# Moving the prefix sums of chunk states from VectorE to ScalarE and GpSimd, with full-height low query passes

## What was changed

The three chunk states of a pair leave their PSUM bank in one ScalarE copy of 128x384 into `sums`. GpSimd adds them up in place, with two additions of 128x128, between its rotations. VectorE has no part in it any more. The low passes of the queries, which took 64 rows each and used a copy of the normalised rows in the upper half (`norm_up`), become passes of 128 rows; each query reports its own end. ScalarE's four normalised tiles of the second layer norm are made in two groups, with the copy of the first pair's chunk states between them.

```diff
-    sums = [("state_sums", 3 * p + 2, 3 * NP, 0) for p in range(NP)]
+    sums = [("chunk_states_ready", p, NP, 0) for p in range(NP)]
@@ GpSimd
+            def state_sums(i, p):
+                pool.wait_ge(s_raw, NP * i + p + 1)
+                for c in range(1, NT - 1):
+                    if c > 1:
+                        pool.wait_ge(s_sum, 6 * i + 2 * p + c - 1)
+                    nc.gpsimd.tensor_tensor(sums[:, p % 2, c, :], sums[:, p % 2, c, :], sums[:, p % 2, c - 1, :], ALU.add)\
+                        .then_inc(s_sum, 1)
@@ GpSimd, body
                 rotate(i, 1, 0)
                 rotate(i, 1, 1)
+                state_sums(i, 0)
                 if has_next:
                     pool.wait_ge(s_ln1, 4 * (i + 1))
                     gather(i + 1)
                 rotate(i, 1, 2)
                 rotate(i, 1, 3)
+                state_sums(i, 1)
                 rotate(i, 2, 0)
...
                 rotate(i, 2, 2)
                 rotate(i, 2, 3)
+                state_sums(i, 2)
                 rsqrt_gn(i, 1)
@@ ScalarE
-                nc.scalar.activation(norm_up[R:P, :], bank_of("norm_t_ready", 0)[0:R, :], ACT.Copy)
...
+            def chunk_states_evac(i, p):
+                if p == 2:
+                    act.wait_ge(s_sumT, NP * i + 1)
+                elif later(i):
+                    act.wait_ge(s_sumT, NP * i - (0 if p == 0 else 1))
+                act.wait_ge(s_kv, NP * i + p + 1)
+                nc.scalar.activation(sums[:, p % 2, :, :].rearrange("p c f -> p (c f)"),
+                                     bank_of("chunk_states_ready", p)[:, 0:(NT - 1) * P], ACT.Copy).then_inc(s_raw, 1)
@@ ScalarE, body
                 keys_evac(i, 0)
                 if has_back:
-                    x2_norm(b)
+                    x2_norm(b, (0, 1))
+                chunk_states_evac(i, 0)
+                if has_back:
+                    x2_norm(b, (2, 3))
                 gate_tanh(i, 0)
                 state_evac(i, 0)
                 if has_back:
                     x2_evac(b)
                 swap_halves(i, 1, 0)
                 att_evac(i, 0)
+                chunk_states_evac(i, 1)
                 swap_halves(i, 1, 1)
...
                 swap_halves(i, 2, 0)
                 att_evac(i, 1)
+                chunk_states_evac(i, 2)
                 swap_halves(i, 2, 1)
@@ TensorE
+                else:
+                    at = slice(p * PC + e * DK, p * PC + (e + 1) * DK)
+                    mm(o[:, :], w_hi[:, at], norm_t[:, :], start=True, stop=False)
+                    last = mm(o[:, :], w_lo[:, at], norm_t[:, :], start=False, stop=True)
                 last.then_inc(s_proj, 1)
-            def project_queries(i, p, turn=0):
-                at = [slice(p * PC + e * DK, p * PC + (e + 1) * DK) for e in (2, 3)]
-                o = []
-                for j in range(2):
-                    o.append(take(pe, i - turn, "rotary_products", NE * p + 2 + j))
-                    mm(o[j][:, :], w_hi[:, at[j]], norm_t[:, :], start=True, stop=False)
-                mm(o[0][:, :], w_lo[0:R, at[0]], norm_t[0:R, :], start=False, stop=True)
-                mm(o[1][:, :], w_lo[R:P, at[1]], norm_up[R:P, :], start=False, stop=True).then_inc(s_proj, 2)
...
-                pe.wait_ge(s_sum, 9 * i + 3 * p + 3)
+                pe.wait_ge(s_sum, 6 * i + 2 * p + 2)
@@ VectorE
-            def state_sums(i, p):
-                dve.wait_ge(s_kv, NP * i + p + 1)
...
-                V.tensor_copy(sums[:, p % 2, 0, :], src[:, 0:P]).then_inc(s_sum, 1)
-                for c in range(1, NT - 1):
-                    dve.wait_ge(s_sum, 9 * i + 3 * p + c)
-                    V.tensor_tensor(sums[:, p % 2, c, :], src[:, c * P:(c + 1) * P], sums[:, p % 2, c - 1, :], ALU.add)\
-                        .then_inc(s_sum, 1)
@@ VectorE, body
                 rotary(i, 1, 1)
-                state_sums(i, 0)
                 mask(i, 0)
...
                 rotary(i, 1, 2)
-                state_sums(i, 1)
                 rotary(i, 1, 3)
...
                 channel_statistics(i, 1)
-                state_sums(i, 2)
                 rotary(i, 2, 3)
```

More of the change, by code:

```diff
@@ L143, in build @@
         norm_t = sb("norm_t", [P, T], f32r)
-        norm_up = sb("norm_up", [P, T], f32r)
         gram = sb("gram", [P, 2, R], f32r)
@@ L230, in build @@
         s_kv = sem("kv_products")
+        s_raw = sem("chunk_states_ready")
         s_sum = sem("state_sums")
@@ L264, in build @@
         by_name = {"rotary_products": s_rotm, "v_ready": s_v, "gate_ready": s_gate, "k_t_ready": s_t,
-                   "state_sums": s_sum, "state_ready": s_state, "probs_ready": s_prob, "att_ready": s_att,
+                   "chunk_states_ready": s_raw, "state_ready": s_state, "probs_ready": s_prob, "att_ready": s_att,
                    "emb_t_ready": s_embt, "ln1_steps": s_ln1, "norm_t_ready": s_normt,
@@ L653, in h2_class_rows, with x2_norm @@
                 nc.scalar.activation(h2_cls[:, :], hb[0][0:NCLS, 0:D], ACT.Copy).then_inc(s_h2c, 1)
[L655 to L660, removed]
+            def x2_norm(b, tiles=range(NT)):
+                if 0 in tiles:
+                    if later(b):
+                        act.wait_ge(s_xc, 16 * b)
+                        act.wait_ge(s_x2T, 2 * b)
+                    act.wait_ge(s_ln2, 10 * b + 10)
+                for t in tiles:
                     nc.scalar.activation(x2[:, t, :], hb[t // 2][:, (t % 2) * D:(t % 2 + 1) * D], ACT.Identity,
@@ L823, in project @@
                 o = take(pe, i - turn, "rotary_products", NE * p + e)
[L824 to L829, removed]
-                last.then_inc(s_proj, 1)
-            def project_queries(i, p, turn=0):
-                at = [slice(p * PC + e * DK, p * PC + (e + 1) * DK) for e in (2, 3)]
-                o = []
-                for j in range(2):
-                    o.append(take(pe, i - turn, "rotary_products", NE * p + 2 + j))
-                    mm(o[j][:, :], w_hi[:, at[j]], norm_t[:, :], start=True, stop=False)
-                mm(o[0][:, :], w_lo[0:R, at[0]], norm_t[0:R, :], start=False, stop=True)
-                mm(o[1][:, :], w_lo[R:P, at[1]], norm_up[R:P, :], start=False, stop=True).then_inc(s_proj, 2)
+                if e < 2:
+                    keys = slice(p * PC, p * PC + KC)
+                    for k in range(2):
+                        tok = norm_t[:, (2 * e + k) * P:(2 * e + k + 1) * P]
+                        part = o[:, k * KC:(k + 1) * KC]
+                        mm(part, tok, w_hi[:, keys], start=True, stop=False)
+                        last = mm(part, tok, w_lo[:, keys], start=False, stop=True)
+                else:
+                    at = slice(p * PC + e * DK, p * PC + (e + 1) * DK)
+                    mm(o[:, :], w_hi[:, at], norm_t[:, :], start=True, stop=False)
+                    last = mm(o[:, :], w_lo[:, at], norm_t[:, :], start=False, stop=True)
+                last.then_inc(s_proj, 1)
             def project_v(i, t, turn=0):
@@ L878, in key_values @@
                     pe.wait_ge(s_v, NT * (i + 1))
-                o = take(pe, i, "state_sums", 3 * p + 2)
+                o = take(pe, i, "chunk_states_ready", p)
                 for c in range(NT - 1):
@@ L984, in body @@
                     turn_x2(b)
-                project_queries(i, 1)
+                project(i, 1, 2)
+                project(i, 1, 3)
                 outputs(i, 0)
@@ L1010, in body @@
                     hidden(b, 4)
-                project_queries(i, 2)
+                project(i, 2, 2)
+                project(i, 2, 3)
                 outputs(i, 1)
@@ L1032, in body @@
                 if has_next:
-                    project_queries(i + 1, 0, NEXT)
+                    project(i + 1, 0, 2, NEXT)
+                    project(i + 1, 0, 3, NEXT)
                 if has_back:
@@ L1079, in _ @@
             pe.wait_ge(s_tab, FILLS * NP)
-            for e in range(2):
+            for e in range(NE):
                 project(0, 0, e, NEXT)
-            project_queries(0, 0, NEXT)
             project_v(0, 0, NEXT)
```

## The program it belongs to

```python
h = einsum('bsr,dr->bsd', embed_table[ids], proj_up)        # 32 x 512 x 192
Q = xpos((ln(h) @ Wq).reshape(B, T, 6, 128), +1)
K = xpos((ln(h) @ Wk).reshape(B, T, 6, 128), -1)
V = (ln(h) @ Wv).reshape(B, T, 6, 64)
scores = einsum('bihd,bjhd->bhij', Q, K) * 128 ** -0.5 * decay_mask
out = einsum('bhij,bjhv->bihv', scores, V)
h = h + (groupnorm(out) * silu(ln(h) @ Wg)) @ Wo
h = h + ffn(ln(h))          # 192 -> 768 -> 192, gelu; 6 routed rows per sequence
```

## The kernel as it stood

| | |
|---|---|
| Time, median of 3 runs | 1672.32 us (1672.03 to 1673.65) |
| Time of the profiled execution | 1667.54 us, span 1665.7 us |
| Busy, share of the span | TensorE 1603.8 us (96%), VectorE 1360.0 us (82%), ScalarE 903.4 us (54%), GpSimd 736.6 us (44%) |
| The chain of work that ended last | PE 85%, DVE 8%, issue 3%, ACT 3% |
| Busy time in 52 us of the loop (780 to 832 us) | PE 51.38, DVE 44.50, ACT 29.68, POOL 23.96 us |
| ScalarE copy of 128x384 from PSUM (v, L598) | 489 ns mean |
| VectorE sums of one pair (L1224, L1227 twice) | medians of 280, 291 and 291 ns |
| Five full-height passes of one hidden chunk (L954 three times, L956 twice) | 802.15 to 803.36 us |
| Granted TensorE clock | 0.991 of full speed over the span |

### Its profile

The page is one execution under the profiler, slowest core; times in us unless marked ns, Lnnn a source line. Parts: engine busy times, 40 slices in busy tenths (PEclk is TensorE's granted clock), DMA queues, the critical chain, the costliest instruction groups (busy, mean ns, idle before and its releaser), DMA issues.

```text
span 1665.7 us, 38503 instructions
## 1 busy us (share of the span) xinstructions
PE 1603.8 (96%) x12676; PEld 1423.5 (85%) x12676; DVE 1360.0 (82%) x3105; ACT 903.4 (54%) x1650; POOL 736.6 (44%) x678
## 2 busy tenths in 40 slices
PE   6889999999999999999999999999999999999988
PEld 3778888888888888889888888888888888888877
DVE  4788888888888888888888888888888888888852
ACT  4455555655555565555555655556555555565533
POOL 2444444544444444444454444445444444444310
PEclk9899999999999999999999999999999999999999
DMA  8000000000000000000000000000000000000042
GB/s 225 4 5 13 13 10 12 8 10 11 13 13 10 13 8 8 13 13 12 10 8 13 8 13 13 10 12 8 9 12 13 13 10 8 13 8 13 10 140 72
DMA packets 45092, 34.40 MB, mean 21 GB/s; under 512 B 10320, under 2 KB 40976, under 8 KB 44880
## 3 DMA queue, kind: packets, MB, share of 16 engines
q1 hardware_dynamic: 40976, 29.94, 6.5%
q0 software_dynamic: 4096, 4.20, 1.1%
HBM read 21.24 MB, written 12.88 MB: 20 GB/s over the span
## 4 chain that ended last, share of the span: by engine, by line
PE 85%; DVE 8%; issue 3%; ACT 3%; DMA 1%; POOL 0%; ACTq 0%; DVEq 0%; POOLq 0%
PE resid L966 16%; PE ring L902 11%; PE resid L933 7%; PE ring L954 6%; PE ring L914 6%; PE ring L918 4%; PE ring L956 4%; PE ring L871 4%; PE ring L883 3%; PE ring L838 3%; PE ring L828 3%; PE ring L839 2%; PE ring L829 2%; PE ring L944 2%; DVE rot_c L1206 2%
## 5 line engine op out<-in xcount | busy, mean ns | idle before, releaser
L515 POOL TENSOR_TENSOR q_t<-rot_c,rot_s 128x512 f32<-128x512 f32 x192 | 245.2, 1278 | 273.2 <-DVE rot_s L1207 273.1
L515 POOL TENSOR_TENSOR kr<-rot_c,rot_s 128x512 f32<-128x512 f32 x192 | 243.7, 1276 | 223.7 <-DVE rot_s L1202 223.6
L966 PE MATMUL resid<-fc,hid 128*128 128x192 f32 x1536 | 274.2, 331 | 0.0
L966 PEld LDWEIGHTS resid<-fc,hid 128*128 128x128 f32 x1536 | 247.0, 190 | 12.6 <-issue 12.5
L676 ACT ACTIVATE hid<-ring,fc_b 128x512 f32<-128x512 f32 x192 | 132.0, 688 | 150.1 <-PE ring L956 146.3
L902 PE MATMUL ring<-q_t,k_t 128*128 128x128 f32 x1536 | 190.5, 277 | 0.0
L902 PEld LDWEIGHTS ring<-q_t,k_t 128*128 128x128 f32 x1536 | 179.3, 192 | 5.8 <-issue 5.5
L954 PE MATMUL ring<-x_t,fc_hi 128*128 128x512 f32 x576 | 177.6, 417 | 1.4 <-DVE x_t L1297 1.4
L616 ACT ACTIVATE k_t<-ring 128x512 f32<-128x512 f32 x192 | 104.6, 598 | 124.1 <-PE ring L871 124.0
L598 ACT ACTIVATE v<-ring 128x384 f32<-128x384 f32 x128 | 59.3, 489 | 189.5 <-PE ring L846 189.4
L1207 DVE TENSOR_TENSOR rot_s<-rot_s,sin_q 128x512 f32<-128x512 f32 x192 | 153.6, 800 | 0.0
(11 more groups left out here) (160 smaller groups left out, 3470.7 us busy)
## 6 DMA issues: line engine op xcount, KB each, us to landing
out<-res SPq DMA_DIRECT2D x32, 192.0 KB, 2.0
out<-res SPq DMA_DIRECT2D x32, 96.0 KB
out<-res SPq DMA_DIRECT2D x32, 91.5 KB
emb<-in_table,ids POOLq DMA_INDIRECT x128, 2.4
sin_q<-in_sin_t SPq DMA_DIRECT2D x6, 256.0 KB, 7.2
sin_k<-in_sin_t SPq DMA_DIRECT2D x3, 512.0 KB, 6.8
sin_k<-in_ain_t SPq DMA_DIRECT2D x4, 384.0 KB, 5.0
sin_q<-in_ain_t SPq DMA_DIRECT2D x4, 384.0 KB, 6.5
```

Source lines behind the costliest of these rows:

```text
L515: nc.gpsimd.tensor_tensor(o, rot_c[:, n % 3, :], rot_s[:, n % 3, :], ALU.add).then_inc(s_rot, 1)
L966: last = mm(hb[t // 2][:, (t % 2) * D:(t % 2 + 1) * D], hid[:, m, t * P:(t + 1) * P], fc2[:, m, :], start=False, stop=m == NF - 1, skip_gr ...
```

## A guess before measuring

TensorE was taken as the bound, every wait of it paid in full: 0.8 plus 0.6 us over 31 sequences, 43 us, less 4 for query passes, on 1672 gave about 1711 us, range 1685 to 1728.

## On the chip

Run time went up by 2.6%.

The changed kernel takes 1715.72 us (median of 4 runs, 1715.09 to 1716.44) against 1672.17 us for the kernel before beside it: a ratio of 1.0262, 95% interval 1.0248 to 1.0275. It is 43.5 us slower.

The account below looks back on a forecast made before the run.

Parts of the forecast that it names:

- The sum: Whole kernel: 0.8 plus 0.6 us over 31 sequences, 43 us more, less 4, on 1672: about 1711 us.
- First pair: GpSimd's sums come behind its two key rotations, so TensorE's transposes start near 835.9: 0.8 us of new wait.
- Second pair: ScalarE's copy ahead of the second query's half swap delays rotary and rotation 0.5 us; head moments come 0.6 us later.
- Third pair: Last pair of chunk states: 7 us lie between products and transposes, so no loss.
- Query passes: Low query passes at full height: 0.97 against 1.01 us, 0.04 us in favour, 96 times, 4 us off.
- The bound: TensorE is busy 51.4 of the 52 us of a sequence, so at most 0.6 us a sequence can be won.
- The way to the other side: Adds come in time, lighter VectorE removes the 0.58 us wait before head moments (18 us): 1650 us; chance of faster 0.10.

## Afterwards

### Why the prediction was right in its time, and where its steps were not

**Main cause.** The kernel got 43.5 us slower (1672.2 to 1715.7) because work that had lain in VectorE's slack became work that TensorE, busy 96% of the time, waits for: GpSimd's two additions per pair (0.99 us) stand behind its rotations, and one ScalarE copy (0.49 us) stands ahead of a half swap. TensorE's waits for the sums went from nothing to 48.7 us, while its old wait of 20.3 us before the head moments vanished behind them. With the additions left out and the copy moved behind the swap the kernel took 1668.9 us.

**The sum.** Forecast 1711 us, 4.7 short. By the turn of one sequence the forecast was 0.8 us for the first pair, 0.6 for the second and 0.12 back from the query passes; measured were 0.90, 0.58 and 0.11, and a turn grew from 49.02 to 50.40 us.

**First pair: right.** It was forecast that the sums would come behind the two key rotations and TensorE would wait 0.8 us more. It starts the transposes 0.85 us later, the next step 0.90. With only the additions moved between the rotations this loss was 0.00. An addition took 0.46 us, not the estimated 0.4.

**Second pair: right in size, one wait on the way not seen.** Forecast: the copy delays swap, rotary and rotation by 0.5 us, the transposes of the sums come 1.3 us later, and the head moments only 0.6, as their old wait of 0.58 us is used up. Measured, beyond the 0.94 us that TensorE was late by then: the transposes 1.36 us later, the head moments 0.67, the step behind them 0.58. But 0.41 of the 1.36 falls earlier, at a gate product that reuses the PSUM bank of the late query product and so waits for VectorE's rotary; the prediction did not follow the ring of banks there. With only the copy moved behind the swap, this delay fell from 0.41 to 0.12 us, a turn got 0.28 us shorter and the kernel took 1707.7 us.

**Third pair: right.** It was forecast that 7 us between the products and their transposes leave nothing to lose. From the first pair's head moments to the last pair's a turn took 28.48 us before and 28.25 after, so nothing grew.

**Query passes: right in sum by luck, wrong place by place.** Forecast was 0.04 us off each of 96 groups of passes, 4 us in all, read at one place of the turn and taken as the same at all three. Alone in the kernel before, full-height passes gave a ratio of 0.9981 (0.9969 to 0.9992), 3 us. At the place that was read, a group got 0.06 us shorter (1.01 to 0.95), and the twelve matmuls behind it 0.10 us, which was not forecast. At the other two, where weights of 64 columns follow, the group got 0.04 and 0.03 us longer (1.07 to 1.11, 0.99 to 1.02). In the old form TensorE's weight loads stood still 0.37 us going into the half-height passes and 0.24 us coming out; in the new one they still stop for 0.36 us where the 64-column weights follow. The Trainium skill, "TensorEngine Tiling (Array Packing)", section Key Properties, says that changing the tiling mode drains TensorE; the trace agrees, with 35.0 us of idle time before the 96 half-height weight loads, gone after the change.

**The bound: a wrong figure.** The prediction took 52 us for a sequence, with at most 0.6 us to be won. A turn takes 49.02 us; 52 us was only the width of the window read. The 0.6 us of idle time per turn was about right (the wait before the head moments is 0.58).

**The way to the other side: refuted.** It said that with the sums in time a lighter VectorE would remove the 0.58 us wait before the head moments. With the additions moved ahead, TensorE waited for no sums, yet that wait grew from 0.58 to 1.35 us, and the kernel took 1703.2 us. Even with no additions at all it stayed at 0.57. What sets it is the half swap on ScalarE and then VectorE's rotary; the sums VectorE gave up had run while it waited for the swap (a turn took 48.90 us with no additions and 48.91 with full-height query passes and VectorE's sums).

**What the prediction did not see.** GpSimd and VectorE hold each other up when both read all their operands from SBUF. With additions ahead and copy late, a VectorE product took 1.09 us instead of 0.68, and a one-column operation 1.13 instead of 0.42, ending 0.02 us after the GpSimd rotation; GpSimd's two additions, begun under the product, took 1.45 us instead of 0.99. They met there because the additions make GpSimd's four gathers late, and these the rotation behind them (0.89 us after its input was ready, before 0.08). The Trainium skill, "SBUF — State Buffer", section SBUF: two separate sides, calls the pair of ports that the two share an exclusive lock, kept for a whole instruction, and counts VectorE operations with two SBUF inputs, beside a GpSimd one that reads SBUF, among those that need it; these durations agree. The trace of the kernel before showed such holds already: the product's median is 0.68 us, its mean 0.80, its longest 1.38. In the changed kernel as it is, this costs little, because the late swap keeps the VectorE product clear of the rotation (0.68 us there); it is why mending the order of both lists wins back only 11 us (1704.5 us). By the turn: additions and copy in place 1.38 us over before; with both moved 1.03; with the additions gone as well, 0.12 under.

**Left open.** With the additions given back to VectorE and the copies left on ScalarE a turn took 49.70 us, 0.70 less than in the changed kernel (1692.8 us). How these 0.70 us divide between queueing on GpSimd and the port was not taken further apart, nor the 0.68 us that were left over the kernel before, and no order of GpSimd's list was tried in which its gathers make room.

### What to carry to other kernels

Before moving work to an engine that is 44% busy, look at what stands in front of it in that engine's list, and who waits behind it: 1 us of additions a pair in an engine with idle time cost TensorE 0.9 us at the first pair, while the same sums had been free on an engine that was 82% busy, because they ran in a wait. Reading one operand from PSUM kept VectorE's sums out of GpSimd's way; copied to SBUF first, they no longer were. When a product takes a bank from a ring, those who read what the bank held last are on its path. And a gain read at one place of a loop has to be read at the others too: of three groups of query passes one got shorter and two longer.

### What the runs showed of the hardware

- An operation that is held up shows as a longer instruction, not as idle time: a one-column VectorE operation was recorded with 1.13 us under a GpSimd rotation, with 0.22 us at its shortest in the kernel before, so a duration above its group's smallest may hold a wait.
- Two VectorE additions of 128x128 took 0.62 us with one input in PSUM beside GpSimd rotations, and 1.58 us with both in SBUF. A single one alone took the same either way (medians 0.291 and 0.293 us).
- GpSimd adds 128x128 in 0.456 us and 128x512 in 1.28 us (medians), so the addition is 36% as long for a quarter of the columns.
- Two half-height passes of 512 columns side by side took 0.42 us to the next step, two full-height ones 0.46; but the two high passes in front of them took 0.58 us instead of 0.49. Running together lost 0.06 us where weights of 128 columns followed, and won 0.04 and 0.03 us where weights of 64 columns followed.
